# Where the softmax denominators and the filler units stand in the attention loop of an adaLN transformer layer

## What was changed

The denominators of a half are summed at the end of that half, behind a wait for its eighth exponential, and no longer in the first round of the next. The unit of position 0 is split over rounds 0 and 1, four matmuls each, and that of position 1 stands whole in round 2. On VectorE the normalisation is split: its reciprocals stand before the evacuation of position 1, its transpose and product after it. Two `mod_sum`s stand in each odd half of a part in place of one in every half, and two ternary units in each of the halves 45, 47, 57 and 59 in place of one in each of 42 to 49, with two buffers for their output. The denominators' evacuation comes before the copy of the finished segment (`head_out`).

```diff
-    tern = sb("tern", [128, D], BF16, 202)
+    terns = [sb("tern0", [128, D], BF16, 202), sb("tern1", [128, D], BF16, 138)]
...
-    PARTW = {w + kc: (n, kc, j) for n, (_, w, j) in enumerate(PART) for kc in range(8)}
+    MODS = {w + kc: (8 * n + kc - 1, 8 * n + kc)
+            for n, (_, w, j) in enumerate(PART) for kc in (1, 3, 5, 7)}
...
-                if h + 2 in PARTW:
-                    n, kc, _ = PARTW[h + 2]
-                    mod_load(PART[n][0], kc, 8 * n + kc)
+                for n in MODS.get(h + 2, ()):
+                    mod_load(PART[n // 8][0], n % 8, n)
...
+            def reciprocals():
+                v.drain()
+                for q in (0, 32, 64, 96):
+                    v.tensor_copy(dsw[q:q + 32, :], dsum[q ^ 32:(q ^ 32) + 32, :])
+                v.drain()
+                v.tensor_tensor(dsw[:, :], dsum[:, :], dsw[:, :], ALU.add)
+                v.drain()
+                v.reciprocal(ru[:, :], dsw[:, :])
+                v.drain()
+                v.tensor_copy(rt[:, 1, :].rearrange("p (b c) -> p b c", c=32),
+                              ru[:, :].unsqueeze(2).broadcast_to([128, 16, 32]))
...
-                    v.wait_ge(d_tt, 16 * i)
+                    v.wait_ge(s_tn, i)
...
+                if i >= 2:
+                    v.wait_ge(d_tt[i % 2], 16 * (i // 2))
+                v.tensor_scalar(terns[i % 2][:, :], enc[:, :], 1.0, gbc[:, o:o + 1],
...
+                if h >= 1:
+                    denominators(h - 1)
                 if h >= 2 and h % 2 == 0:
                     head_out(h // 2 - 1)
-                if h >= 1:
-                    denominators(h - 1)
                 if h in NGAP:
                     norm_out(h)
                 evacuate(h, 0)
                 if h >= 2 and h % 2 == 0:
+                    reciprocals()
+                for n in MODS.get(h, ()):
+                    mod_sum(n % 8, n, PART[n // 8][2])
+                evacuate(h, 1)
+                if h >= 2 and h % 2 == 0:
                     normalise(h // 2 - 1)
-                if h in PARTW:
-                    n, kc, j = PARTW[h]
-                    mod_sum(kc, 8 * n + kc, j)
-                if 42 <= h < 50:
-                    ternary(h - 42)
+                if h in (45, 47, 57, 59):
+                    i = 2 * (45, 47, 57, 59).index(h)
+                    ternary(i)
+                    ternary(i + 1)
...
-                evacuate(h, 1)
...
                         pv(8 * h - 2)
                         pv(8 * h - 1)
-                        dn(h - 1)
+                    fill(h, 0, range(0, 4))
                 elif b == 1:
                     norm(h)
-                    fill(h, 0, range(0, 8))
+                    fill(h, 0, range(4, 8))
                 elif b == 2:
...
                     for s in range(8 * h, 8 * h + 3):
                         pv(s)
-                    fill(h, 1, range(0, 4))
+                    fill(h, 1, range(0, 8))
                 else:
-                    fill(h, 1, range(4, 8))
                     for s in range(8 * h + 3, 8 * h + 6):
                         pv(s)
-            t.wait_ge(s_exp, NS)
+                    t.wait_ge(s_exp, 8 * h + 8)
+                    dn(h)
             pv(NS - 2)
             pv(NS - 1)
-            dn(63)
```

More of the change, by code:

```diff
@@ L170, in build_nc @@
     d_m = [sem(f"d_m{i}") for i in range(2)]
-    d_pk, d_tt = sem("d_pk"), sem("d_tt")
+    d_pk = sem("d_pk")
+    d_tt = [sem(f"d_tt{i}") for i in range(2)]
     d_wo = [sem(f"d_wo{i}") for i in range(4)]
@@ L213, in build_nc @@
     IDX, PLACE = {}, {}
[L214 to L217, removed]
+    for h in range(64):
+        for pos, u in ((0, FX.get(h)), (1, FY.get(h)), (2, ("D", h, 0))):
+            if u:
                 IDX[(h, pos)] = len(PLACE)
@@ L271, in _ @@
                 sy.wait_ge(s_tn, i + 1)
-                sy.dma_start_transpose(wtf[:, :, o * 128:(o + 1) * 128], tern[:, :]
-                                       ).then_inc(d_tt, 16)
+                sy.dma_start_transpose(wtf[:, :, o * 128:(o + 1) * 128],
+                                       terns[i % 2][:, :]
+                                       ).then_inc(d_tt[i % 2], 16)
             for i in range(4):
@@ L634, in denominators @@
                     v.tensor_tensor(dsum[:, :], dsum[:, :], rt[:, 0, 0:512:32], ALU.add)
-            def normalise(n):
-                p, qb = seg(n)
+            def reciprocals():
                 v.drain()
@@ L647, in normalise @@
                               ru[:, :].unsqueeze(2).broadcast_to([128, 16, 32]))
+            def normalise(n):
+                p, qb = seg(n)
                 v.drain()
@@ L718, in ternary @@
                 v.drain()
-                v.tensor_scalar(tern[:, :], enc[:, :], 1.0, gbc[:, o:o + 1],
+                if i >= 2:
+                    v.wait_ge(d_tt[i % 2], 16 * (i // 2))
+                v.tensor_scalar(terns[i % 2][:, :], enc[:, :], 1.0, gbc[:, o:o + 1],
                                 ALU.subtract, ALU.mult).then_inc(s_tn, 1)
@@ L749, in _ @@
                                         ).then_inc(s_wo, 1)
-                evacuate(h, 1)
+            denominators(63)
             head_out(31)
-            denominators(63)
+            reciprocals()
             normalise(31)
@@ L1008, in _ @@
                         t.wait_ge(s_fe, len(PLACE))
-                        t.wait_ge(d_tt, 128)
+                        t.wait_ge(d_tt[0], 64)
+                        t.wait_ge(d_tt[1], 64)
                     if i >= 2:
```

## What the kernel has to compute

```python
mod = (silu(c) @ wmod).reshape(B, 6, 1, -1)          # sa, ca, ga, sb, cb, gb
ga, gb = (2 * (g >= 0) - 1) * maximum(abs(g), 0.25)  # each of the two gates
h = layernorm(x) * (1 + ca) + sa
x = x + ga * attention(layernorm(h) * ln_g + ln_b)   # 16 heads of 64, softmax, Wq Wk Wv Wo
h = layernorm(x) * (1 + cb) + sb
a = 127 / max(abs(h))                                # per row
h = clip(round(h * a), -128, 127) / a
out = x + gb * (h @ ternary(packed_weight) * weight_scale + bias)
```

## Where the time went without the edit

| | before |
|---|---|
| time, median of 3 runs | 893.21 us (891.3 to 911.32) |
| the profiled execution | 891.74 us |
| its span, slowest core | 890.1 us |
| TensorE matmul busy | 706.4 us (79%) |
| VectorE busy | 551.4 us (62%) |
| ScalarE busy | 653.2 us (73%) |
| GpSimd busy | 112.4 us (13%) |
| the 512 exponentials (L461) | 524.6 us busy, from 149.6 to about 739.5 us |
| idle of ScalarE just before them | 68.7 us, of which 64.7 ended by a score matmul |
| granted TensorE clock, the 8 cores | 0.957 to 0.967 |

### One profiled run, no edit

The page is one execution under the profiler, slowest core; times in us unless marked ns, Lnnn a source line. Parts: engine busy times, 40 slices in busy tenths (PEclk is TensorE's granted clock), DMA queues, the critical chain, the costliest instruction groups (busy, mean ns, idle before and its releaser), DMA issues.

```text
span 890.1 us, 14823 instructions; the slowest of 8 cores (881.4 to 890.1 us)
## 1 busy us (share of the span) xinstructions
PE 706.4 (79%) x4576; PEld 244.7 (27%) x4576; DVE 551.4 (62%) x1222; ACT 653.2 (73%) x726; POOL 112.4 (13%) x156
## 2 busy tenths in 40 slices
PE   0940998999999888888879787887887767879877
PEld 0410433323333222222223222222222222324332
DVE  5187734455456456666666666666664466788885
ACT  1034874998989999989977897797999893554452
POOL 1030001000000111101110111001000011223331
PEclk9975999999999999999989999999999999989999
DMA  8999251020020114124132114232210233355534
GB/s 225 313 254 147 54 72 25 5 20 2 1 25 2 48 29 91 48 73 83 61 119 25 49 48 84 25 84 60 60 49 1 96 100 114 104 145 154 161 101 166
DMA packets 77581, 73.84 MB, mean 83 GB/s; under 512 B 61760, under 2 KB 63808, under 8 KB 77504
## 3 DMA queue, kind: packets, MB, share of 16 engines
q1 hardware_dynamic: 51344, 39.86, 17.0%
q0 software_dynamic: 26160, 33.04, 16.2%
HBM read 60.31 MB, written 8.39 MB: 77 GB/s over the span
## 4 chain that ended last, share of the span: by engine, by line
PE 42%; DVE 21%; ACT 15%; issue 10%; DMA 6%; DVEq 3%; SPq 1%; ACTq 1%; POOL 1%; POOLq 0%
PE PS L925 11%; ACT pr L461 11%; PE PS L863 10%; PE PS L881 6%; PE PS L870 5%; DMA x2T<-yr 3%; DVE rt L629 3%; PE PS L807 2%; DVE x L761 2%; DVE hr L791 2%; DVE hr L794 2%; ACT jkb L469 2%; DMA wst<-wmod 2%; PE PS L1014 2%; PE PS L831 1%
## 5 line engine op out<-in xcount | busy, mean ns | idle before, releaser
L461 ACT ACTIVATE pr<-PS,negB 128x1024 bf16<-128x1024 f32 x512 | 524.6, 1130 | 68.7 <-PE PS L865 64.7
L863 PE MATMUL PS<-q_st,k_st 64*128 64x512 bf16 x512 | 154.7, 382 | 56.1 <-ACT pr L461 54.3
L865 PE MATMUL PS<-q_st,k_st 64*128 64x512 bf16 x512 | 156.4, 386 | 0.0
L870 PE MATMUL PS<-pr,vv 128*64 128x512 bf16 x512 | 148.2, 392 | 0.6 <-ACT pr L461 0.6
L872 PE MATMUL PS<-pr,vv 128*64 128x512 bf16 x512 | 148.3, 392 | 0.0
L863 PEld LDWEIGHTS PS<-q_st,k_st 64*128 64x128 bf16 x512 | 30.5, 93 | 165.8 <-issue 165.8
L881 PE MATMUL PS<-pr,onesb 128*32 128x512 bf16 x1024 | 68.3, 387 | 9.3 <-DVE vv L688 3.9
L1014 PE MATMUL PS<-wtf,qT 128*128 128x512 bf16 x256 | 61.5, 398 | 17.1 <-DVE x L768 17.1
L925 PE MATMUL PS<-x2T,wk 128*128 128x512 bf16 x224 | 57.3, 402 | 13.7 <-DVE rt L629 13.0
L870 PEld LDWEIGHTS PS<-pr,vv 128*64 128x64 bf16 x512 | 40.8, 109 | 96.4 <-issue 83.5
L998 PE MATMUL PS<-wop,attn 128*128 128x512 bf16 x256 | 59.1, 386 | 7.3 <-DVE x L761 7.3
(11 more groups left out here) (138 smaller groups left out, 945.0 us busy)
## 6 DMA issues: line engine op xcount, KB each, us to landing
wst<-wmod POOLq DMA_DIRECT2D x32, 512.0 KB, 3.9
wst<-wmod SPq DMA_DIRECT2D x16, 512.0 KB, 19.3
xr<-x SPq DMA_DIRECT2D x16, 512.0 KB, 4.4
out<-x SPq DMA_DIRECT2D x16, 512.0 KB, 3.9
xt<-x SPq DMA_DIRECT2D x8, 512.0 KB, 13.0
xt<-x POOLq DMA_DIRECT2D x8, 512.0 KB, 9.9
wos<-wo POOLq DMA_DIRECT2D x8, 512.0 KB, 4.9
wq<-wq POOLq DMA_DIRECT2D x8, 256.0 KB, 5.6
```

What stands on the lines that cost most here:

```text
L461: a.activation(pr(s)[:, :], bank2(2 * (s % 3)), AF.Exp, bias=negB[:, c:c + 1], scale=0.125).then_inc(s_exp, 1)
L863: t.matmul(PS[:, b, :], k_st[0:64, p % 2, e], q_st[0:64, p % 2, c], start=True, stop=True)
L865: t.matmul(PS[:, b + 1, :], k_st[64:128, p % 2, e], q_st[64:128, p % 2, c], start=True, stop=True, tile_position=(64, 0)).then_inc(s_qk, 1)
L870: t.matmul(PS[0:64, 6, :], vvs[p // 4][:, j, 2 * (p % 4), :], pr(s)[:, 0:512], start=(j == 0), stop=(j == 15))
```

## Forecast, written ahead of the run

ScalarE was taken to set the pace in the attention loop, waiting for scores behind TensorE's filler. From 893 us, minus 10 in disturbed stretches, plus 4 in regular halves, it predicted 887 us, range 862 to 906.

## Timing with the edit

The edit cost 1.3% of the run time.

| | before | after |
|---|---|---|
| time, median | 893.71 us (4 runs) | 904.58 us (4 runs, 902.74 to 905.28) |
| the profiled execution | 891.74 us | 905.28 us |
| its span, slowest core | 890.1 us | 903.6 us |
| granted TensorE clock, the 8 cores | 0.957 to 0.967 | 0.951 to 0.959 |

The ratio after to before is 1.0128, with a 95% interval of 1.0100 to 1.0155: the change makes the kernel slower by 1.3%, clear of the noise. (Runs well above the fastest of the same kernel are left out of all ratios: 911.32 and 904.85 us of before, and 946.48 us in the last experiment.)

What follows compares the result with a forecast made beforehand.

Steps and rivals of the forecast that it cites:

- the regular halves: Attention-loop halves outside the disturbed stretches: expected to gain nothing or lose 3 to 5 us in all, 4 in the sum.
- the disturbed stretches: Few attention-loop stretches where fillers stood behind modulation sums and ternary units: moving that work to odd halves gains about 10 us.
- the double norms: Even halves where two query norms meet: the new wait there was put near 2.4 us.
- the new stop against the old one: Per pair of halves: about 1.3 us lost waiting on VectorE after the change, against 1.2 us of score waits before.
- two stalls with a falling clock: Attention-loop stalls like that at 553.9 us, where ScalarE waited 4.02 us: two removed and a third shortened, about 10 us.
- its way to slower: Clock falling each time two query norms meet in an even half, seven times some 3 to 4 us: 911 us; slower 0.14.

Runs made afterwards that it cites:

- the last experiment: The changed kernel with the denominators of halves 56 to 62 back in the first round of the next half: 901.05 us, ratio to before 1.0100.

## Looking back

### Why the prediction was wrong

The prediction was 887 us (862 to 906), with 4 us lost in the regular halves and 10 us gained in the disturbed stretches. (A half is 8 of the loop's 512 steps and has four rounds of two steps; a pair is an even half and the odd one behind it.) Measured were 904.58 us, 1.3% slower than before. The value lies inside the range, but near its upper end and 18 us above the forecast: a small gain was forecast and the change is a loss. That the value still lies in the range is luck.

**The main cause of the measured outcome** is the new order of TensorE, with the denominators at the end of their half. With that order put back (and VectorE's copy of the segment ahead of the denominators again), the kernel took 881.61 us, 1.1% faster than before. Of the 23 us that the order costs in the attention loop, 13 lie in halves 16 to 55. There the cost is VectorE's chain in even halves, which reaches past the point where the denominators now want their transpose; TensorE's filler and the scores behind it wait. With 1.5 us of that chain moved to the odd half those halves gave back 30 us and the kernel took 872.1 us; with 0.71 us of work (and 0.45 us of gap) added to it, it took 924.88 us.

**The sum against the loop.** Forecast were 4 us lost in the regular halves, 10 us gained in the disturbed ones and nothing in the tail, in all a gain of 6 us. The attention loop lost 13 us: 2 in halves 2 to 15, 5 in halves 16 to 31 and 7 in the last eight, with a gain of only 1 us in halves 32 to 49, where the moved work stands. So the term of 10 us failed by 9 us, the missing tail by 7 us and the regular halves by about 3 us.

**The mechanism in regular halves: right.** The prediction said that the filler of an odd half would wait for VectorE and lose about 1.3 us per pair of halves, near 2.4 us where two query norms meet. The trace has stops of 1.26, 1.27 and 1.38 us, and 2.19 and 2.38 us at the double norms.

**Its sum: too small, and mis-sized.** "To lose 3 to 5 us in all" set the new stop against the old one, 1.3 against 1.2 us. Over four pairs, one of them with a double norm, the stops add up to 6.1 us against 5.6, and the sixteen exponentials between them take 16.55 us where two runs of eight took 16.3: between their starts there are steps of 1.10 and 1.21 us where before has 1.00, so the scores of the other rounds arrive a little late, too. These four pairs take 72.34 instead of 70.81 us; halves 16 to 31 lost 4.6 us and halves 2 to 15 another 2.2. In halves 2 to 15 a third limit appears, which the prediction did not price. The value projection stands whole in round 2 beside three value steps, and denominators in round 3: both rounds then take TensorE 2.28 us, while ScalarE takes 8.15 us for eight exponentials, about 2.0 us for a round. Timeline of TensorE in the changed kernel, half 3 (rounds 2 and 3 and the start of the next half):

```profile
189.74 0.37 PE L873 MATMUL PS<-q_st,k_st 64*128 64x512 bf16 x1 [0.29 <-ACT pr L462]
...
191.04 1.05 PE L929 MATMUL PS<-wv,x2T 128*128 128x256 bf16 x8
192.02 0.39 PE L873 MATMUL PS<-q_st,k_st 64*128 64x512 bf16 x1
...
193.33 1.05 PE L891 MATMUL PS<-pr,onesb 128*32 128x512 bf16 x16
194.31 0.39 PE L873 MATMUL PS<-q_st,k_st 64*128 64x512 bf16 x1
```

This fits what two runs measured in these halves: moving VectorE's transpose and product to the odd half helped little (129.8 to 127.2 us), while TensorE's old order took 123.2 us. No run moved the value projection alone.

**The 10 us of the disturbed stretches: the step that turned the sign.** Moving the modulation and ternary work was to remove two stalls with a falling clock and shorten a third. With TensorE's old order it did: halves 32 to 49 fell from 179.8 to 171.1 us. With the new order the same halves took 178.7 us, so nearly all of this gain was given back. The prediction added the two effects as if they stood in different halves; they stand in the same ones. Part of what was given back is not the new stop: halves 32 and 34, where a modulation sum stands whole in round 2, took 10.0 and 11.2 us against 8.9 and 9.9 before, and kept that with VectorE's product moved.

**The tail: missing from the sum.** Nothing was said of the last eight halves. They have one filler of keys or queries in all and ran almost without a stop before. They grew from 65.6 to 72.5 us, while the time at half clock in them rose from 0.9 to 13.3 us per core; with the denominators put back there alone they took 66.0 us and the kernel 901.05 us. The prediction had a falling clock as its way to slower, but tied it to the double norms, seven times. Six of those stand ahead of the last eight halves, on each of the 8 cores, and the clock fell at 16 of the 48: in half 17 on six cores, in halves 25 and 33 on two each, in 41 and 49 on three each, in half 9 on none.

### What to carry to other kernels

Asking for a result earlier helps only if the engine that must clear the way is free by then: add up that engine's own chain from its last forced start, not its busy share (61% here). When a change cuts one round's work in two, price every round that receives a piece, and also the stretches without fillers. And moving 1.5 us of another engine's work into an idle stretch can be worth more than reordering the engine that visibly waits: here 32 us, against 23 us for putting TensorE's order back. The old order together with the moved product was not run.

### What the runs showed of the hardware

TensorE's granted clock has two levels in these traces, 2.4 GHz and half of it. On the profiled core of the changed kernel, in half 35, it fell right behind a wait of 2.30 us, and the score matmuls behind it took 0.60 instead of 0.39 us (timeline of TensorE):

```profile
486.86 0.81 PE L935 MATMUL PS<-x2T,wk 128*128 128x512 bf16 x3 [2.30 <-DVE rt L630]
487.60 0.60 PE L873 MATMUL PS<-q_st,k_st 64*128 64x512 bf16 x1
```

A wait of 2.54 us at 317.79 us brought no fall on this core, but at the same place of the program, half 17, the clock fell on six of the eight cores, from 0.5 us ahead of the end of such a wait to 1.1 us behind it, with waits of 2.32 to 2.54 us. So the length of a wait alone does not tell whether the clock falls. Over a whole kernel longer waits and more time at half clock still went together: in halves 2 to 55 the changed kernel spent 10.7 us per core at half clock, with 0.71 us more work on VectorE in even halves 36.7 us, and with VectorE's product moved out of them 1.3 us.

In the tail falls came without any wait for VectorE. From the windows view of the changed kernel (start and end, length, then busy time and instructions of TensorE's matmuls, its weight loads, VectorE, ScalarE and GpSimd, then granted clock, DMA share and GB/s):

```profile
710.00:716.00 6.00, 3.95 (x40) 1.10 (x38) 5.12 (x9) 6.00 (x7) 0.56 (x1) 1.00 0.92 338
716.00:720.00 4.00, 3.47 (x20) 0.76 (x20) 0.43 (x1) 3.99 (x5) 0.00 (x0) 0.57 0.83 141
720.00:733.00 13.00, 8.27 (x80) 2.37 (x73) 10.06 (x20) 11.97 (x13) 1.92 (x4) 1.00 0.14 38
733.00:737.00 4.00, 3.81 (x20) 0.85 (x16) 0.78 (x1) 3.99 (x5) 1.05 (x2) 0.57 0.96 329
```

Ahead of both falls TensorE was busy for some 64 to 66% of the stretch (3.95 of 6.00 us, 8.27 of 13.00 us) and its clock was full. The Trainium skill (TensorE: Matmul & The Clock Gate, section What's actually happening) says that the gate goes by how busy TensorE has been recently. That agrees with these rows, but over the last eight halves as a whole the busy share does not tell the kernels apart: 73% before (48.94 of 67.20 us) with a clock of 0.97, 73% after (52.71 of 72.70 us) with 0.91, and 74% with the denominators put back there (48.74 of 66.00 us) with 0.97. So how the same work is spread over the rounds seems to count as well. That one run moved the denominators and with them the half-clock time; which feature of the spread counts is only argued.
